# One more round of the local pipeline moved behind the start of attention's lead, in a vision-tower kernel

## The edit

VectorE's loop of full local rounds still has UNITS + 4 rounds, but `product_parts` and the two memsets that open attention's buffers now come before the last of them. The small matmul that feeds `product_parts` is issued ahead of the value sums of round UNITS + 2. TensorE's and ScalarE's loops have one round fewer; the steps of that round become steps of attention's list: O (turn of the window outputs), P (projection), R (residual) and one more X. Bank 0 and bank 7 are waited for at their first use in attention, where TensorE waited for both before the lead, and the bank model starts with other values.

```diff
-            for n in range(PAIRS):
-                work += [("M", 0, n)] + {1: [("N", UNITS - 1, 0)], 5: [("X", UNITS - 2, 0)], 9: [("X", UNITS - 1, 0)]}.get(n, [])
+            u = UNITS - 1
+            local_rest = {1: [("O", u, 0)], 2: [("X", u - 2, 0)], 3: [("P", u, 0)], 5: [("R", u, 0)], 6: [("N", u, 0)], 8: [("X", u - 1, 0)], 11: [("X", u, 0)]}
+            for n in range(PAIRS):
+                work += [("M", 0, n)] + local_rest.get(n, [])
...
-            free[2] = math.inf
+            free[0], free[2], free[7] = 2500, math.inf, math.inf
...
+                if kind == "R":
+                    dve = max(dve, pe + 1500) + 700
+                    free[7] = dve + 200
+                    continue
...
 # ScalarE
-            for it in range(UNITS + 4):
+            for it in range(UNITS + 3):
...
-            tokens_t_copy(UNITS - 3)
+            tokens_t_copy(UNITS - 4)
...
-                        tokens_t_copy(UNITS - 2)
-                        tokens_t_copy(UNITS - 1)
+                        out_t_copy(UNITS - 1)
+                        for u in range(UNITS - 3, UNITS):
+                            tokens_t_copy(u)
...
 # TensorE
-            for it in range(UNITS + 4):
+            for it in range(UNITS + 3):
...
+                    if it == UNITS + 2 and work is weighted_values:
+                        t.wait_ge(S["product_max_ready"], 2)
+                        t.matmul(bank[1][:, 320:321], ones[0:1, :], sc[0:1, 3:4], start=True, stop=True).then_inc(S["glob_products_ready"], 1)
...
-            t.wait_ge(S["win_out_picked"], UNITS)
-            t.wait_ge(S["residual_ready"], UNITS + 1)
...
-                if k == 2 and k not in last_use:
-                    t.wait_ge(S["tokens_t_copied"], UNITS)
+                if k not in last_use:
+                    if k == 0:
+                        t.wait_ge(S["win_out_picked"], UNITS)
+                    elif k == 7:
+                        t.wait_ge(S["residual_ready"], UNITS + 1)
+                    elif k == 2:
+                        t.wait_ge(S["tokens_t_copied"], UNITS)
...
 # VectorE
-                if uo is not None:
+                if uo is not None and uo < UNITS - 1:
                     residual(uo)
...
-                elif it == UNITS + 3:
-                    product_parts()
-
-            for it in range(UNITS + 4):
+
+            for it in range(UNITS + 3):
                 local_round(it)
-            v.wait_ge(S["win_out_ready"], UNITS)
+            product_parts()
             ch(v.memset(un[:, HF:], 1.0))
             v.memset(zm, 0.0).then_inc(S["window_phase_done"], 1)
             v.wait_ge(S["window_phase_done"], 1)
+            local_round(UNITS + 3)
```

More of the change, by code:

```diff
@@ L370, in writes @@
             return 1 if (kind, n) == ("E", TILES - 1) else WRITES[kind]
-        WRITES = {"E": 2, "M": 2, "L": 1, "Q": 1, "T": 1, "F": 2, "V": 0, "N": 0, "X": 0}
+        WRITES = {"E": 2, "M": 2, "L": 1, "Q": 1, "T": 1, "F": 2, "V": 0, "N": 0, "X": 0, "O": 0, "P": 0, "R": 0}
         STEP_NS = {"E": 136, "V": 270, "M": 222, "Q": 138, "T": 40, "F": 112, "L": 120}
@@ L400, in bank_order @@
                     continue
-                if kind == "X":
-                    if i == UNITS - 1:
+                if kind == "R":
+                    dve = max(dve, pe + 1500) + 700
+                    free[7] = dve + 200
+                    continue
+                if kind in "OPX":
+                    if (kind, i) == ("X", UNITS - 1):
                         free[2] = pe + 2500
@@ L975, in _ @@
                     t.matmul(bank[1][0:1, 192:320], sc[:, 0:1], ident, start=True, stop=True).then_inc(S["glob_products_ready"], 1)
-                elif it == UNITS + 2:
-                    t.wait_ge(S["product_max_ready"], 2)
-                    t.matmul(bank[1][:, 320:321], ones[0:1, :], sc[0:1, 3:4], start=True, stop=True).then_inc(S["glob_products_ready"], 1)
             t.wait_ge(S["product_part_ready"], 3)
             t.wait_ge(S["window_phase_done"], 1)
-            t.wait_ge(S["win_out_picked"], UNITS)
-            t.wait_ge(S["residual_ready"], UNITS + 1)
             t.wait_ge(S["scores_max_ready"], 2 * UNITS)
@@ L1119, in _ @@
                     tokens_turn(i)
+                elif kind == "O":
+                    out_turn(i)
+                elif kind == "P":
+                    project(i)
             def keep_warm(bk_, n):
@@ L1503, in _ @@
                     close(i)
+                elif kind == "R":
+                    residual(i)
                 elif kind == "N":
```

## The program it belongs to

```python
h = local(x)                                     # 4x4 shifted windows, 8 heads: softmax(QK/s + pos + mask) V, then w2
h = h + attn(layernorm(h), Wq, Wk, Wv)           # softmax(q k^T) v / sqrt(64), 3136 keys for each query
h = h + experts(layernorm(h), Wr, br, W1, b1, W2, b2, gamma, beta)

def attn(x, Wq, Wk, Wv):
    q, k, v = x @ Wq.T, x @ Wk.T, x @ Wv.T
    return (softmax(q @ k.T) * 64 ** -0.5) @ v
```

## Baseline

| quantity | value |
|---|---|
| median of 3 runs | 1006.76 us (1002.76 to 1008.26) |
| profiled execution | 1006.3 us, its span 1004.5 us |
| TensorE (PE) busy | 928.3 us, 92% |
| VectorE (DVE) busy | 745.8 us, 74% |
| ScalarE (ACT) busy | 655.4 us, 65% |
| mean granted TensorE clock | 0.964 of full speed |

### One profiled run, no edit

One profiled execution on the slowest core, in us unless ns is written; L12 is line 12 of the kernel. 1 busy time (PEld: TensorE's weight loads), 2 busy tenths in 40 slices (PEclk: granted clock), 3 DMA queues, 4 the chain that ended last, 5 costly groups with the idle time before them and its releaser, 6 DMA issues.

```text
span 1004.5 us, 29039 instructions
## 1 busy us (share of the span) xinstructions
PE 928.3 (92%) x11923; PEld 608.8 (61%) x11923; DVE 745.8 (74%) x1588; ACT 655.4 (65%) x1428; POOL 213.5 (21%) x287
## 2 busy tenths in 40 slices
PE   4589999858999999999999999999999999999992
PEld 3477778634566666666666666666666666775651
DVE  6479999977777787777877787778777877513875
ACT  3479889713666666666666666666666666754881
POOL 3336665540000000000000000000000000010896
PEclk9799999966999999999999999999999999989996
DMA  9650000000000000000000000000000000001234
GB/s 155 72 67 4 4 4 4 4 1 2 2 1 2 2 2 1 2 1 2 2 1 2 2 2 1 2 1 2 2 2 1 2 2 1 2 1 43 65 97 101
DMA packets 48746, 16.71 MB, mean 17 GB/s; under 512 B 44200, under 2 KB 48360, under 8 KB 48616
## 3 DMA queue, kind: packets, MB, share of 16 engines
q1 hardware_dynamic: 48192, 14.28, 8.9%
q10 hardware_dynamic: 424, 0.58, 0.2%
HBM read 11.51 MB, written 6.49 MB: 18 GB/s over the span
## 4 chain that ended last, share of the span: by engine, by line
PE 82%; DVE 7%; issue 3%; ACT 3%; SPq 2%; POOL 2%; DMA 1%; ACTq 0%; DVEq 0%; POOLq 0%
PE banks L1100 26%; PE bank L1082 22%; PE bank L1022 7%; PE banks L1082 4%; ACT scr L731 2%; PE bank L1182 2%; PE bank L925 2%; DVE scr L1445 2%; PE banks L888 2%; PE bank L1011 2%; PE bank L1171 1%; DVE scr L1368 1%; PE bank L943 1%; PE banks L1171 1%; PE banks L1096 1%
## 5 line engine op out<-in xcount | busy, mean ns | idle before, releaser
L785 ACT ACTIVATE scr<-bank,sc 128x320 f32<-128x320 f32 (+1 forms) x816 | 369.0, 540 | 139.6 <-PE bank L1082 134.7
L1445 DVE TENSOR_REDUCE scr<-bank 128x1 f32<-128x512 f32 x517 | 325.0, 683 | 51.2 <-PE bank L1022 43.1
L1100 PE MATMUL banks<-scr,xv 128*64 128x320 f32 (+1 forms) x1920 | 303.8, 430 | 0.0
L1082 PE MATMUL bank<-scr,xt 128*64 128x320 f16 (+1 forms) x3264 | 270.4, 298 | 0.4 <-DVE scr L1457 0.4
L1082 PEld LDWEIGHTS bank<-scr,xt 128*64 128x64 f16 x3264 | 185.2, 110 | 68.0 <-issue 14.9
L612 POOL TENSOR_TENSOR ln_s<-ln_s,nhalf 128x5 f32<-128x5 f32 x50 | 59.3, 1186 | 560.1 <-DVE ln_s L1241 482.9
L1100 PEld LDWEIGHTS banks<-scr,xv 128*64 128x64 f32 x1920 | 129.9, 137 | 67.8 <-issue 9.9
L1022 PE MATMUL bank<-xt,scr 64*128 64x512 f16 x517 | 95.8, 393 | 5.7 <-DVE scr L1445 5.7
L785 ACT ACTIVATE scr<-banks,sc 128x320 f32<-128x320 f32 (+1 forms) x144 | 77.8, 541 | 25.8 <-PE banks L1082 25.2
L1368 DVE TENSOR_SCALAR scr<-scr,cs 128x320 f32<-128x320 f32 x160 | 71.2, 492 | 1.3 <-ACT scr L710 1.3
L1473 DVE RECIPROCAL scr<-bank 128x2 f32<-128x2 f32 (+1 forms) x33 | 5.7, 172 | 84.4 <-PE bank L1058 84.4
(11 more groups left out here) (254 smaller groups left out, 1309.7 us busy)
## 6 DMA issues: line engine op xcount, KB each, us to landing
scr<-in_x SPq DMA_DIRECT2D x6, 756.0 KB, 8.6
tokens<-scr SPq DMA_DIRECT2D x20, 160.0 KB, 2.1
out<-tokens SPq DMA_DIRECT2D x52, 56.0 KB
scr<-in_experts SPq DMA_DIRECT2D x8, 129.0 KB, 2.1
scr<-in_x SPq DMA_DIRECT2D x2, 476.0 KB, 8.0
scr<-in_x SPq DMA_DIRECT2D x2, 280.0 KB, 6.4
cs<-in_cst ACTq DMA_DIRECT2D x1, 342.0 KB, 4.7
wt<-in_wts SPq DMA_DIRECT2D x1, 299.0 KB, 4.4
```

The lines of the kernel that those rows point to most:

```text
L785: a.activation(p32[g % NP][:, HF * hf:HF * hf + half(i)], out_bank("E", i, k, hf)[:, 0:half(i)], ACT.Exp, scale=sc[:, 1:2]).then_inc(S["ex ...
L1082: l = t.matmul(bk_[64 * side:64 * side + 64, 0:n], xt[:, c0:c0 + 64], q[i % 3][:, n * hf:n * hf + n], start=j == 0, stop=j == 1)
L1100: l = t.matmul(bank[4][64 * hf:64 * hf + 64, 0:half(i)], xv[:, kt, :], p32[s % NP][:, HF * hf:HF * hf + half(i)], start=k == 0, stop=k == ...
L1445: v.tensor_reduce(mxk[i % 2][:, n // NKC, k:k + 1], out_bank("M", i, n, side)[:, 0:KC], AX.X, ALU.max).then_inc(S["job_used"], 1)
```

## Timing with the edit

New time over old: 0.9962, so close to no change.

The changed kernel takes 1001.45 us, the median of 20 runs (997.91 to 1004.77), against 1004.53 us for the kernel before in the same runs (1002.09 to 1008.26). The ratio, taken from all runs and not from the two medians (which differ by 3.1 us), is 0.9962, with a 95% interval of 0.9952 to 0.9973: 3.8 us faster, between 2.7 and 4.8. That is within half a per cent, on the fast side.

The account below looks back on a forecast made before the run. VectorE was taken to set the pace of attention's lead, TensorE behind it. First maximum 4.8 us earlier, less 0.7 and some 0.6, net about 3.5: 1006.8 - 3.5 = 1003.3 us, 8 in 10 between 999.5 and 1008.0.

Parts of the forecast that it names:

- The parts fill the wait for the value sums: Hand-over, VectorE: with the small matmul early, parts and memsets (3.6 us) start at 204.8 and end near 208.4 us.
- The query projection overlaps the local round: Hand-over: the query projection runs beside VectorE's last local round, which takes 2.7 us and ends at 211.1 us.
- The first maximum 4.8 us earlier: Start of attention's lead: after two query subtractions (about 1.0 us), first row maximum at 212.1 instead of 216.90 us.
- only waits disappear, and no work of VectorE: Hand-over, VectorE: its work all remains and the gain comes from removed waits; net about 3.5 us.
- Given back in the lead, 0.7 + 0.6 us: Attention's lead: loses 0.7 us to the residual, some 0.6 to transposes and projection between TensorE's products with five banks open.
- Carried unchanged to the end: Attention behind the lead: the net 3.5 us reaches the end unchanged, as TensorE has no slack.
- The way to a loss, new bank choices that cost each unit 0.5 us: All twenty attention units: changed bank choices add TensorE waits, 10 us in all, giving 1013 us; slower given 0.12.
- a better bank order: Attention's units: better-fitting banks bring a gain over 0.5%, where the hand-over alone just misses 5.0 us; faster given 0.30.

## Looking back

### Why the kernel became 3.8 us faster, and what of the forecast held

The forecast was 1003.3 us from 1006.8, a gain of 3.5 us; 3.8 us (2.7 to 4.8) were measured. The forecast's 1006.8 us came from 3 runs of the kernel before, which took 1004.53 us in the 20 runs beside the changed kernel; so 1001.45 us lies 1.9 us below the forecast, though the gain is only 0.3 us larger. In what follows, the first maximum is where VectorE starts the row maxima of attention's first unit, the first energies are TensorE's first matmuls behind these maxima, and the lead is the time between the two; the parts are the scaled weights' product in its three pieces, without which no query can be projected. Times of these are counted from the end of the residual of round UNITS + 2, in one profiled execution of each kernel.

The main cause of the outcome is that VectorE, which sets the pace from the last local rounds to the first energies, mostly stopped waiting there: its idle time in that stretch fell from 5.20 to 1.69 us, and the first energies came 4.61 us sooner, 29.90 against 34.51 us. Of these, 3.51 us are waits; the other 1.10 us are operations that ran faster, most of them the parts, away from GpSimd's work. With the parts alone put back behind the last local round, all else of the change kept, the first energies came at 34.70 us, and the kernel took 1005.43 us, a ratio to the kernel before of 0.9990 (0.9969 to 1.0010) where the full change has 0.9962.

- **The parts fill the wait for the value sums.** The forecast let them start at once after the residual, thanks to the early small matmul. They did: the residual's operation ran from 203.18 for 0.48 us, the first of the parts started at 203.58. With that matmul alone put back behind the value sums they waited 2.47 us, and the first maximum came 8.31 us after the residual, where it came after 6.06. The kernel's time does not show this step: with the matmul put back it was 1001.87 us, a ratio to the kernel before of 0.9969 (0.9951 to 0.9986).
- **The query projection overlaps the local round.** Held, and it is the larger share. With the parts ahead but the local round still ended before attention, the first energies came 1.77 us sooner than before (32.74 against 34.51 us), and the kernel took 1003.11 us, a ratio of 0.9981 (0.9962 to 0.9999); the full change brings 4.61. The other 2.84 us come from letting the round run beside the query projection and its copies, less what the lead pays; by an estimate, some 0.5 us of them are the clock of that one execution, in which the local projection took 1.48 us at a granted clock of 0.58, and 0.94 us at 1.00 in the kernel before. The overlap needs the early parts: with the local steps moved into attention's list and the parts made late, nothing was gained at the first energies (34.70 us), since TensorE cannot project queries before the parts are ready.
- **The first maximum 4.8 us earlier.** Mis-sized: it was 6.07 us earlier, 6.06 against 12.13 us after the residual. The term that was off is the parts with their memsets, put at 3.6 us from their time in the kernel before; in the new place they took 2.74 us (203.58 to 206.32). In the old place they had overlapped GpSimd's scaling of tokens, which the move mostly avoids: with GpSimd idle, in the kernel with the small matmul put back, they took 2.45 us. So the forecast's step that only waits disappear, and no work of VectorE, held for the operations but not for their time: VectorE's busy time up to the first energies fell by 1.10 us. The local round was put at 2.7 us and took 2.65, the two query subtractions at 1.0 and took 0.8.
- **Given back in the lead, 0.7 + 0.6 us.** Nearly so: the lead grew by 1.46 us, from 22.38 to 23.84. VectorE is busy in it for 0.62 us more, where the residual's two operations now stand, and it waits once, 0.84 us, behind the local projection's six matmuls, which took 1.67 us at a granted clock of 0.50. Whether more open banks would have covered this wait was not tested. The lead without the moved steps kept 22.38 us in the kernel with the parts alone ahead.
- **Carried unchanged to the end.** Held where TensorE is busy without a gap: from the first unit's copy of sums to the last one's, attention took 620.61 us before and 620.77 us after, and between 620.62 and 620.63 us in the kernels with the parts alone ahead and with the parts behind the round. Between the first energies and the first of these copies the changed kernel was 0.73 us shorter (35.38 against 36.11 us), with a granted clock that rose sooner, and from the last copy to the end the five kernels scatter between 105.9 and 110.1 us; no run shows either to be the change's. The traces' 4.61 us lies within the interval of the measured gain, 2.7 to 4.8 us, as the forecast's 3.5 does, so the time alone could not have shown that the first maximum was mis-sized. That the forecast of the gain came so close to 3.8 us is in part luck.
- **The way to a loss, new bank choices that cost each unit 0.5 us.** It did not happen, nor did the gain that the forecast held possible from a better bank order: behind the lead the choices are the old ones renamed, 1683 of 1685, and the length of attention is the same. This follows from the two kernels' lists and traces; no run was made for it.

### What to carry to other kernels

At a hand-over between two stages, list the waits of the engine that sets the pace there, and put into each of them work that depends on nothing late; then let the producer of the next stage start on that work's result while the rest of the old stage runs. The second move needs the first: with the work moved alone this kernel gained 1.77 us at the first energies, with the steps moved alone nothing, with both 4.61. Count waits and not only operations, since an in-order engine pays for a small matmul placed behind a long group of others (2.47 us here), and size the moved work by how long it takes beside what runs at the new place.

### What the hardware showed beyond that

Some of VectorE's operations took two to three times as long where certain GpSimd operations overlapped them. In the kernel with the parts behind the round, the same 128x128 subtraction ran once ahead of GpSimd's multiplication of tokens and once beside it (VectorE, then GpSimd, from its timeline):

```profile
211.96 0.29 DVE L1306 TENSOR_TENSOR an<-an,a 128x128 f32<-128x128 f32 x1
...
212.55 0.79 DVE L1306 TENSOR_TENSOR an<-an,a 128x128 f32<-128x128 f32 x1
```

```profile
211.23 1.17 POOL L618 TENSOR_TENSOR ln_s<-ln_s,nhalf 128x5 f32<-128x5 f32 x1 [4.52 <-DVE ln_s L1431]
212.48 0.71 POOL L601 TENSOR_TENSOR xv<-ln_c,ln_s 128x315 f32<-128x315 f32 x1
```

The second one was held until just after GpSimd's end at 213.19 and ended at 213.34. The scaling by a column did the same: 0.29 us with GpSimd idle (in the kernel with the matmul behind), 0.59 us in the changed kernel, where it ended at 204.55 and GpSimd's subtraction at 204.47. The parts with their memsets took 2.45 us with GpSimd idle, 2.74 in the changed kernel, 2.93 with the parts behind the round and 3.57 in the kernel before, and the delays of such single operations make up the differences. The Trainium skill states in SBUF — State Buffer, section "Who interferes with whom", that a VectorE instruction with two SBUF inputs contends with a GpSimd instruction that reads SBUF, that one in a mode with two ports contends with GpSimd too, and that the later one waits for the whole of the other. For the multiplication of tokens the traces agree, with the numbers above. For GpSimd's small power operation of 211.23 to 212.40 they do not: the first subtraction shown, and a scaling of 0.29 us from 211.38 in the same kernel, ran beside it without delay.

The granted clock of TensorE differs between the traces in the stretch where VectorE sets the pace, and behind it. In the lead it was 0.50 before and 0.64 after, and yet the lead grew, so the clock there is not what made the kernel faster. The windows behind the first energies, of the kernel before and of the changed one:

```profile
242.00:243.00 1.00, 1.00 (x10) 0.66 (x8) 0.00 (x0) 0.99 (x3) 0.00 (x0) 0.50 0.00 0
243.00:244.00 1.00, 1.00 (x14) 0.72 (x12) 0.00 (x0) 0.99 (x3) 0.00 (x0) 0.72 0.00 0
```

```profile
235.00:236.00 1.00, 1.00 (x12) 0.65 (x10) 1.00 (x2) 0.99 (x3) 0.00 (x0) 0.50 0.00 0
236.00:237.00 1.00, 1.00 (x16) 0.79 (x14) 0.02 (x1) 0.99 (x3) 0.00 (x0) 0.82 0.00 0
```

The lower level (0.50, 1.2 GHz) still held for about 4 us behind the first energies at 239.28 before, and for under 3 us behind 233.56 after, with TensorE busy throughout. From the first energies to the copy of unit 0's sums took 36.11 and 35.38 us, and 35.31, 34.84 and 35.52 us in the kernels with the parts behind the round, with the small matmul behind the value sums, and with the parts and the matmul ahead, alone; this is one profiled execution each, and how much of it belongs to the change stays open.
